# Softmax attention: work in pairs of heads, whole turns and copies, one run of pieces, a fourth query buffer

### What does this kernel compute?

```python
logits = jnp.einsum('bqhd,bkhd->bhqk', q, k) * scale
w = jax.nn.softmax(logits, axis=-1)
attn = jnp.einsum('bhqk,bkhd->bqhd', w, v)
```

### What does the change do?

Queries and keys of a step are turned by eight transposes in one go, and copied out whole: `keep_q` is one copy of 1024 columns instead of two of 512, `keep_k` two of 1024 instead of four of 512. `values` does both key halves of a quad in one run of 8 products instead of two runs of 4. Such work stands behind every second head only: the key turn behind head 1, the second quad of the step before and its turn back behind head 3, the query turn and that of the maxima behind head 5, the first quad and a turn back behind head 7. `row_max` is four heads ahead instead of five, there are four query buffers `qT` instead of three, the maxima are turned into a place of their own in bank 7 (`p_max`) instead of into `p_turn`, and `turn_back` waits for `qm_ready`, since it writes the same bank. The copies of ScalarE and VectorE move to other heads accordingly.

```diff
@@ -842,7 +842,7 @@
     QUAD = 4
     VR = P // QUAD
     PAIRS = G // 2
-    AHEAD = 5
+    AHEAD = 4
     with ExitStack() as ctx:
         def sb(name, shape, dt=F32):
             return ctx.enter_context(nc.sbuf_tensor(name, shape, dt))
@@ -857,7 +857,7 @@
         kpad = sb("kpad", [P, TB, G, R], F32R)
         mpad = sb("mpad", [P, TB, P], F32R)
         marks, mask = sb("marks", [P, 2, P]), sb("mask", [P, 2])
-        qT = [sb(f"qT{i}", [P, PAIRS, S], F32R) for i in range(3)]
+        qT = [sb(f"qT{i}", [P, PAIRS, S], F32R) for i in range(4)]
         kT = [sb(f"kT{i}", [P, PAIRS, 2, S], F32R) for i in range(3)]
         probs = [sb(f"probs{h}", [P, TB, S]) for h in range(G)]
         pvs = [sb(f"pvs{i}", [P, S]) for i in range(2)]
@@ -870,6 +870,7 @@
         p_shift = [banks[:, 4 + i].rearrange("p (t s) -> p t s", t=TB) for i in range(2)]
         p_pv = banks[:, 6, 0:S]
         p_back = banks[:, 7, 0:S].rearrange("p (t h d) -> p t h d", t=TB, h=QUAD)
+        p_max = banks[:, 7, S:2 * S]
 
         bout_landed, consts, cleared = sem("bout_landed"), sem("consts3"), sem("cleared")
         zeroed, marked, mask_turned, mask_ready = sem("zeroed3"), sem("marked"), sem("mask_turned"), sem("mask_ready")
@@ -915,13 +916,13 @@
 
                 qp = qpad[n % 2]
                 q, k = part(Q, n, XD), part(K, n, XD)
-                wait(pool, q_turned, 2 * (n - 1))
+                wait(pool, q_turned, n - 1)
                 by_one = one[:, :].unsqueeze(2).unsqueeze(3).to_broadcast([P, TB, G, XD])
                 pool.tensor_tensor(qp[:, :, :, 0:XD], q, by_one, ALU.mult)
                 pool.tensor_copy(qp[:, :, :, D0:D0 + XD], q).then_inc(q_hi, 1)
                 pool.wait_ge(q_hi, n + 1)
                 pool.tensor_tensor(qp[:, :, :, XD:M0], q, qp[:, :, :, 0:XD].bitcast(F32), ALU.subtract).then_inc(padded, 1)
-                wait(pool, k_turned, 2 * n)
+                wait(pool, k_turned, n)
                 pool.tensor_copy(kpad[:, :, :, 0:XD], k)
                 pool.tensor_copy(kpad[:, :, :, XD:M0], k).then_inc(k_hi, 1)
                 pool.wait_ge(k_hi, n + 1)
@@ -952,20 +953,17 @@
 
         @block.scalar
         def _(act):
-            def keep_k(n, half, r):
-
-                act.wait_ge(k_turned, 2 * n + half + 1)
+            def keep_k(n, r):
+
+                act.wait_ge(k_turned, n + 1)
 
                 wait(act, shifted, G * (n - 2))
-                pairs = slice(2 * half, 2 * half + 2)
-                k = act.activation(kT[n % 3][:, pairs, r], p_turn[:, pairs], ACT.Copy, scale=mask[:, r:r + 1])
-                if r == 1:
-                    k.then_inc(kT_ready, 1)
+                act.activation(kT[n % 3][:, :, r], p_turn, ACT.Copy, scale=mask[:, r:r + 1]).then_inc(kT_ready, 1)
 
             def keep_m(n):
                 act.wait_ge(m_turned, n + 1)
                 rows = slice(MAXES, MAXES + 2 * G)
-                act.copy(qT[n % 3][rows], p_turn[rows, 0].unsqueeze(1).to_broadcast([2 * G, PAIRS, S])).then_inc(qm_ready, 1)
+                act.copy(qT[n % 4][rows], p_max[rows].unsqueeze(1).to_broadcast([2 * G, PAIRS, S])).then_inc(qm_ready, 1)
 
             def exps(n, h):
                 act.wait_ge(shifted, G * n + h + 1)
@@ -981,22 +979,22 @@
 
             act.wait_ge(mask_ready, 1)
             for n in range(2):
-                for half in range(2):
-                    for r in range(2):
-                        keep_k(n, half, r)
+                for r in range(2):
+                    keep_k(n, r)
             keep_m(0)
             for n in range(N):
                 for h in range(G):
                     exps(n, h)
-                    if h < 4 and n + 2 < N:
-                        keep_k(n + 2, h // 2, h % 2)
+                    if h == 0 and n:
+                        keep_pv(n - 1, 0)
+                    if h in (1, 2) and n + 2 < N:
+                        keep_k(n + 2, h - 1)
                     if h == 4 and n:
                         keep_pv(n - 1, 1)
-                    if h == 4 and n + 1 < N:
+                    if h == 6 and n + 1 < N:
                         keep_m(n + 1)
-                    if h == 7:
-                        keep_pv(n, 0)
-            keep_pv(N - 1, 1)
+            for quad in range(2):
+                keep_pv(N - 1, quad)
 
         @block.vector
         def _(dve):
@@ -1007,12 +1005,11 @@
             dve.wait_ge(mask_turned, 1)
             dve.tensor_copy(mask[:, :], p_turn[:, 2:4, 0]).then_inc(mask_ready, 1)
 
-            def keep_q(n, half):
-                dve.wait_ge(q_turned, 2 * n + half + 1)
-
-                wait(dve, shifted, G * (n - 3) + QUAD * (half + 1))
-                pairs = slice(2 * half, 2 * half + 2)
-                dve.tensor_copy(qT[n % 3][:, pairs], p_turn[:, pairs]).then_inc(qT_ready, 1)
+            def keep_q(n):
+                dve.wait_ge(q_turned, n + 1)
+
+                wait(dve, shifted, G * (n - 3))
+                dve.tensor_copy(qT[n % 4][:, :, :], p_turn).then_inc(qT_ready, 1)
 
             def row_max(n, h):
                 dve.wait_ge(scored, G * n + h + 1)
@@ -1039,74 +1036,68 @@
                                   rsum[quad][:, :, :].unsqueeze(3).to_broadcast([P, TB, QUAD, XD]), ALU.mult).then_inc(written, 1)
 
             for n in range(2):
-                for half in range(2):
-                    keep_q(n, half)
+                keep_q(n)
             for h in range(G):
                 row_max(0, h)
             shift(0)
             for h in range(AHEAD):
                 row_max(1, h)
-            keep_q(2, 0)
+            keep_q(2)
             for n in range(N):
                 for h in range(G):
                     ahead(row_max, n, h)
-                    if h == 0 and n + 2 < N:
-                        keep_q(n + 2, 1)
-                    if h == 0 and n > 1:
+                    if h == 1 and n > 1:
                         write(n - 2, 1)
-                    if h == 2 and n:
+                    if h == 3 and n:
                         write(n - 1, 0)
-                    if h == G - AHEAD and n + 1 < N:
+                    if h == 3 and n + 1 < N:
                         shift(n + 1)
-                    if h == 7 and n + 3 < N:
-                        keep_q(n + 3, 0)
+                    if h == 5 and n + 3 < N:
+                        keep_q(n + 3)
             write(N - 2, 1)
-            write(N - 1, 0)
-            write(N - 1, 1)
+            for quad in range(2):
+                write(N - 1, quad)
 
         @block.tensor
         def _(pe):
-            def turn(pad, half, done):
-
-                for j in (2 * half, 2 * half + 1):
+            def turn(pad, done):
+
+                for j in range(PAIRS):
                     for t in range(TB):
                         mm = pe.transpose(p_turn[:, j, t * P:(t + 1) * P],
                                           pad[:, t, 2 * j:2 * j + 2].rearrange("p h r -> p (h r)").bitcast(F32), ident[:, :])
                 mm.then_inc(done, 1)
 
-            def turn_q(n, half):
+            def turn_q(n):
                 pe.wait_ge(padded, n + 1)
 
                 if n == 0:
                     pe.wait_ge(mask_ready, 1)
-                if n == 1:
-                    pe.wait_ge(kT_ready, half + 1)
-                if n > 1:
-                    pe.wait_ge(qm_ready, n - 1)
-                turn(qpad[n % 2], half, q_turned)
-
-            def turn_k(n, half):
+                else:
+                    pe.wait_ge(kT_ready, 2 * n)
+                turn(qpad[n % 2], q_turned)
+
+            def turn_k(n):
                 pe.wait_ge(k_padded, n + 1)
 
-                pe.wait_ge(qT_ready, 2 * n + half + 1)
-                turn(kpad, half, k_turned)
+                pe.wait_ge(qT_ready, n + 1)
+                turn(kpad, k_turned)
 
             def turn_m(n):
                 pe.wait_ge(shift_lo, n + 1)
 
-                pe.wait_ge(kT_ready, 2 * min(n + 1, N - 1) + 1)
-                if n == N - 1:
-                    pe.wait_ge(qm_ready, n)
+                if n > 1:
+                    pe.wait_ge(written, 2 * (n - 2) + 1)
                 for t in range(TB):
-                    mm = pe.transpose(p_turn[:, 0, t * P:(t + 1) * P], mpad[:, t].bitcast(F32), ident[:, :])
+                    mm = pe.transpose(p_max[:, t * P:(t + 1) * P], mpad[:, t].bitcast(F32), ident[:, :])
                 mm.then_inc(m_turned, 1)
 
             def raw_scores(n, h):
-                pe.wait_ge(qT_ready, 2 * n + h // QUAD + 1)
-                pe.wait_ge(kT_ready, 2 * n + h // QUAD + 1)
+                pe.wait_ge(qT_ready, n + 1)
+                pe.wait_ge(kT_ready, 2 * n + h % 2 + 1)
                 wait(pe, maxed, G * n + h - 1)
                 for t in range(TB):
-                    mm = pe.matmul(p_raw[h % 2][:, t], qT[n % 3][:, h // 2, t * P:(t + 1) * P], kT[n % 3][:, h // 2, h % 2],
```

(67 more changed lines are left out.)

### What does the profiler show before the change?

The page is one execution under the profiler, slowest core; times in us unless marked ns, Lnnn a source line. Parts: engine busy times, 40 slices in busy tenths (PEclk is TensorE's granted clock), DMA queues, the critical chain, the costliest instruction groups (busy, mean ns, idle before and its releaser), DMA issues. The chain is left out here.

```text
span 1905.7 us, 30487 instructions
## 1 busy us (share of the span) xinstructions
PE 1661.6 (87%) x11042; PEld 1417.1 (74%) x11042; DVE 1319.4 (69%) x2342; ACT 816.1 (43%) x1246; POOL 745.6 (39%) x630
## 2 busy tenths in 40 slices
PE   7999999999999599799999967785759999999980
PEld 6988898898889477566666645554559999999970
DVE  6777767777777577577777745546647777777766
ACT  4333323333323233478788752220025555555540
POOL 5233213222222255423223330013327777777750
PEclk9999999999999799799999988887779999999995
DMA  6201001000000100000000000060159999999977
GB/s 221 78 1 49 8 1 34 23 1 1 1 1 1 56 20 14 6 2 1 2 1 2 1 23 0 0 225 22 45 201 270 284 277 283 284 280 281 282 167 273
DMA packets 63541, 177.40 MB, mean 93 GB/s; under 512 B 6192, under 2 KB 20656, under 8 KB 55856
## 3 DMA queue, kind: packets, MB, share of 16 engines
q1 hardware_dynamic: 42352, 126.31, 18.4%
q0 software_dynamic: 21056, 49.30, 12.2%
HBM read 133.64 MB, written 41.94 MB: 92 GB/s over the span
## 5 line engine op out<-in xcount | busy, mean ns | idle before, releaser
L1019 DVE TENSOR_REDUCE top<-banks 128x2 f32<-128x512 f32 x256 | 175.8, 689 | 78.2 <-PE banks L1109 75.4
L224 POOL TENSOR_TENSOR ql<-feat,qh 128x512 fp32r<-128x512 f32 x64 | 92.8, 1449 | 215.7 <-ACT qh L291 215.7
L974 ACT ACTIVATE probs<-banks 128x512 f32<-128x512 f32 x256 | 149.2, 596 | 47.5 <-PE banks L1117 44.0
L439 PE MATMUL banks<-xl,wh 128*128 128x256 f32 x512 | 150.6, 294 | 0.0
L1818 POOL DMA_INDIRECT sums_first<-result,target x47 | 109.6, 2331 | 99.5 <-DVE result L1895 78.9
L439 PE MATMUL banks<-xh,wl 128*128 128x256 f32 x512 | 147.3, 288 | 0.0
L439 PE MATMUL banks<-xh,wh 128*128 128x256 f32 x512 | 146.8, 287 | 0.0
L1878 DVE TENSOR_TENSOR gu_l<-Q,gu_h 128x2048 fp32r<-128x2048 f32 x47 | 107.6, 2289 | 42.7 <-ACT gu_h L1837 42.6
L1837 ACT CAST gu_h<-Q 128x2048 fp32r<-128x2048 f32 x47 | 89.5, 1903 | 88.3 <-DMA Q<-in_w_gu 88.2
L1117 PE MATMUL banks<-qT,kT 128*128 128x256 f32 x512 | 125.4, 326 | 0.5 <-ACT probs L974 0.3
L1809 POOL DMA_INDIRECT rows<-x_rows,source x94 | 107.1, 1139 | 28.8 <-issue 28.8
(11 more groups left out here) (352 smaller groups left out, 5322.5 us busy)
## 6 DMA issues: line engine op xcount, KB each, us to landing
Q<-in_w_gu SPq DMA_DIRECT2D x48, 1024.0 KB, 8.4
Q<-in_w_down SPq DMA_DIRECT2D x48, 512.0 KB, 6.4
w_raw<-in_w_qkv SPq DMA_DIRECT2D x12, 512.0 KB, 5.5
sums_second<-zeros SPq DMA_DIRECT2D x1, 4352.0 KB, 20.2
x_raw<-in_x_cols SPq DMA_DIRECT2D x8, 512.0 KB, 4.5
wo_raw<-in_w_attn_out SPq DMA_DIRECT2D x4, 1024.0 KB, 7.3
X<-in_x_tok SPq DMA_DIRECT2D x1, 4096.0 KB, 14.5
x_rows<-X SPq DMA_DIRECT2D x1, 4096.0 KB, 18.1
```

Of the source, the lines that this page charges most:

```text
L224: pool.tensor_tensor(ql[:, 2 * i:2 * i + 2], feat[:, 2 * i:2 * i + 2], qh[:, 2 * i:2 * i + 2].bitcast(F32), ALU.subtract).then_inc(q_lo, 1)
L439: mm = pe.matmul(out, a, c, start=(i == 0), stop=(i == len(terms) - 1))
L974: act.activation(probs[h][:, :, :], p_shift[h % 2], ACT.Exp).then_inc(exped, 1)
L1019: dve.tensor_reduce(top[n % 2][:, :, h], p_raw[h % 2], AX.X, ALU.max).then_inc(maxed, 1)
```

### How long did it take before?

| | before |
|---|---|
| median of 3 runs | 1906.16 us (1903.72 to 1906.49) |
| the profiled execution | 1907.83 us |
| its span in the trace | 1905.7 us |
| TensorE matmul (PE) busy | 1661.6 us, 87% of the span |
| TensorE weight loads (PEld) busy | 1417.1 us, 74% |
| VectorE (DVE) busy | 1319.4 us, 69% |
| ScalarE (ACT) busy | 816.1 us, 43% |
| GpSimd (POOL) busy | 745.6 us, 39% |

### What did the forecast say?

TensorE was taken to set the pace: 10.48 - 0.8 - 0.22 = 9.45 us a step, about 10.05 with a 0.6 us wait for ScalarE. Saving 0.43 us times 32, 14 us, less about 1, gave 1893 us (1881 to 1902).

### What happened to the run time?

The edit saved 1.4% of the run time.

The changed kernel takes 1879.71 us (median of 4 runs, 1875.85 to 1880.31), beside 1904.94 us for the kernel before in the same comparison (4 runs, 1903.16 to 1906.49): a ratio of 0.9864, 95% interval 0.9846 to 0.9881. That is 25.2 us less, under the low end of the forecast range.

A forecast was written before the change was run, and what follows sets the result against it.

The forecast's parts named there:

- TensorE sets the pace of the stage: Softmax attention, 32 steps of 10.48 us: TensorE is busy 93 of a hundred microseconds, VectorE 76.
- merging the runs gives 0.22 us a step: TensorE's products with V: two merges a step, each two runs made one giving back nearer 0.11 us.
- The waits that go, for the query copies and the maxima: TensorE's waits in a step: 0.35 us, about 0.17 and 0.29, together some 0.8 us, should go.
- a guess of 0.17: TensorE's wait before the second key turn of a step, put at about 0.17 us.
- the term by which TensorE alone would need about 9.45 us a step: Attention step on TensorE without its waits and with merged runs: 10.48 - 0.8 - 0.22 us.
- ScalarE would not let TensorE go that fast: Two 1.1 us kT copies around one exponential make TensorE wait about 0.6 us at head 5's shifted scores.
- A loss of about 1 us for the ends of the stage: Ends of the attention stage: about 1 us off the 14 us gained over 32 steps.
- The way to slower: Whole copies of 1.1 to 1.3 us delay maxima and exponentials, costing 0.9 us or more a step; about 1912 us; slower 0.09.

### Why was the prediction right in direction and wrong in size?

The forecast was 1893 us, between 1881 and 1902, by 0.43 us less in each of the 32 steps; the kernel takes 1879.71, and a step fell by 1.11 us, from 10.48 to 9.37.

The main cause of the measured outcome: TensorE, which sets the pace of the attention steps, has 0.7 us less to do in a step (9.27 to 8.55, start to start) because its score matmuls stand in longer rows and its products with V in runs of 16 matmuls instead of 8, and it waits 0.4 us less (1.22 to 0.82). Either part was tried alone. With nothing changed in the kernel before but the products with V made whole, it took 1882.24 us where the kernel before took 1908.72: 0.61 us a step less work, and 0.29 less wait for the maxima. VectorE's last operation on the maxima took 0.17 us there and not 0.62, as it started just ahead of one of GpSimd's and not during it. With the products of the changed kernel cut apart again, TensorE had 0.65 us more work a step. The earlier query turns alone took the kernel before to 1887.57 us and its 0.76 us of waits for query copies to nothing. The two do not add up: together they gave 1871.77 us and a step of 9.36 us where the plain sum was 8.94, since the wait for VectorE's maxima, 0.17 us with the products alone made whole, stood at 0.49 again.

Point by point:

- That TensorE sets the pace of the stage held: its work and its waits fill the step, while VectorE and ScalarE are busy for 83 and 84 of a hundred microseconds after the change.
- That merging the runs gives 0.22 us a step held as far as it went: the products fell from 2.23 to 1.98 us. What failed is that it was taken for all that the new order gives. A group of score matmuls holds TensorE for 0.32 to 0.34 us when it is the first behind other work or stands ahead of a product with V, and for 0.24 us in a row of its own kind; with heads in pairs, 16 groups fell from 4.88 to 4.40 us. That 0.48 us was in no term.
- The waits that go, for the query copies and the maxima, were put at some 0.8 us a step, which was too small: they were 1.22 us. It was read from the idle time that the trace gives (0.35, 0.29) and a guess of 0.17. The idle time runs from the end of the matmul before, and that end is a modelled one, later than the point from which the next could have started. Starts give 0.50 and 0.26 us for the two key turns and 0.46 for the maxima. The last of these was hardly a matter of heads at all: VectorE's operation of 16 columns that ends the maxima started during an operation of GpSimd, took 0.62 us and ended 0.03 us behind it; it took 0.17 us where it started ahead of GpSimd's. The Trainium skill, in Perfetto Trace Analysis, section Per-instruction lifecycle, says that TensorE's reported end is an estimate out of the instruction's size. The trace agrees: in the changed kernel the matmuls at 1001.28 are listed as 0.40 us long and the next start 0.24 us later.
- So the failed step is the term by which TensorE alone would need about 9.45 us a step. It needs 8.55: 0.48 us less for the score groups, which the sum put at nothing, and 0.4 for the waits, which it put too small.
- That ScalarE would not let TensorE go that fast held in its mechanism: two whole key copies around one exponential make head 5's shifted scores wait. Each copy was put at 1.1 us and took 1.11 to 1.12. That the wait came out so near, 0.65 us for a forecast 0.6, is in part luck: ScalarE was done 3.1 us after the first copy's start and not 3.4, for its operations overlap a little, and head 5's scores start 0.14 us behind that, which was not counted; and TensorE could have started at 2.6 us and not at 2.8. So errors cancel. Halving the copies made the step 0.30 us longer, by just what they cost more. The Trainium skill, in ScalarE: Activation LUTs, section What ACT_TABLE_LOAD costs, gives 280 ns and 0.833 ns a column with one pointer operand; by that page 1024 columns are an estimated 1.13 us, and the trace agrees within 0.02. A second wait of 0.17 us, at the turn back behind the products, was not forecast.
- A loss of about 1 us for the ends of the stage was too small. Whole turns and copies take turns with each other in one place of PSUM before the first scores: the second query turn starts 4.3 us behind the first key turn, and did so after 2.6. So first turn to first exponential grew from 25.7 to 29.5 us; behind the last exponential it was 0.7 us more, 4.5 us in all.
- The way to slower, whole copies that hold up maxima and exponentials by 0.9 us a step beyond what is freed, did not come. They cost the 0.65 us wait, against 1.2 us of waits that went. Its own numbers did not fit together either: 0.9 us in each of 32 steps is 29 us, which gives about 1935 us and not the 1912 that was named.

What stays open: how the 0.61 us of work that whole products saved in the kernel before divide into longer runs and score groups side by side was read from starts and not tried apart. The query turns were not put back late in the changed kernel, so what they are worth there is not known. Why the first score group behind other work costs more, no run shows, and that GpSimd's operation holds VectorE's up is read from the times of 27 steps and was not switched off by itself.

### What carries over to other kernels?

Price a stage of matmuls from start to start, and sort each interval by what stands before and behind it: the same two matmuls cost 0.24 or 0.32 us here by their neighbours, and no busy share or idle column showed it. Before a wait is put down to the distance between two pieces of work, look whether the operation that ends it has its usual length. Take a step apart into work and waits before judging a change: in the changed kernel cutting the products added 0.65 us of work and only 0.17 us of time, and in the kernel before making them whole took 0.61 off the work and 0.90 off the step. Two savings that each hold alone need not add up (8.94 us a step by the sum here, 9.36 measured), so try them together before more is built on the sum.

### What did the runs show that was not expected?

- TensorE's cost of a break: two score matmuls of 256 columns, each with its own weights, take 0.24 us in a row (0.12 each) and 0.32 in the first place behind other work; 8 matmuls with V (four products) take 0.56 us, 16 take 0.99. The Trainium skill, in TensorE: Matmul & The Clock Gate, section Back-to-back issue gap, says that in a stream of weight loads and matmuls the spacing is set by both together; its table has 262 cycles for 256 columns alone, an estimated 0.109 us at 2.4 GHz. The trace has 0.12 us, near to it, in a row only, and 0.16 next to other work.
- VectorE's second operation on the maxima, 128 rows of 16 columns, took 0.17 us, but 0.62 us in the kernel before and 0.68 with both edits, where it started during GpSimd's subtraction on 256 columns, and it then ended 0.03 us behind that one. In the changed kernel the first of the two operations does it, with 0.58 us, and nothing waits for it there.
- Stretches that no edit touched moved by as much as small effects: from the last turn back to the first turn of the experts' rows it took 282.0 us before and between 282.4 and 284.8 in the seven other profiles, and attention began between 763.0 and 766.5 us. Medians that differ by 2 us say nothing of attention; first to last exponential does.
- Two ScalarE copies of 512 columns back to back took 1.28 us, 0.1 less than twice the 0.69 of one alone.
